# Expert tiles loaded as rows and turned by TensorE, with more result slots and a rearranged end, in a graph-network and mixture-of-experts kernel

## The diff under test

- A tile is loaded by a plain DMA as 256 rows into `XW` (4 slots). TensorE turns it with four 128x128 transposes into one half of PSUM bank 3 (`turn`), two tiles ahead of its matmuls and up to eight ahead near the end (`turns_after`). The turned tile is copied to `XTf` by ScalarE while tiles are narrow (`x_copy`) and by VectorE while they are wide.
- There are sixteen result slots `Y` and `XS` in place of eight; loads wait on other semaphores.
- The loop over tiles is written out wholly.
- The moves of the last group go one piece in each tile from tile 14.
- VectorE's split of the hidden product (`hidden_lo`) stands behind the first pair sum from tile 62 on; results are summed and stored in another order, the last block's store is cut in two, and ScalarE's queue issues the last load.
- At the start, the four subtractions of the identity from `adjN` go from GpSimd to VectorE, one sigmoid stands later in ScalarE's order, and one evacuation earlier.

```diff
 WIDE = 2 * UNROLL
-LOOP = 5 * UNROLL
+RING = 2 * UNROLL
+NW = 4
+NS = 10
+LEAD = 2
+MORE = range(50, 62, 2)
 FIRST_SUM = 62
...
+        XW = sb("XW", [P, NW, 2, D], U32)
...
             return a.rearrange(pattern, **k)
-        XS = carve(UNROLL * 2 * 2 * REST, U32, "p (r a w) -> p r a w", r=UNROLL, a=2)
+        XS = carve(RING * 2 * 2 * REST, U32, "p (r a w) -> p r a w", r=RING, a=2)
         XSf = XS.bitcast(F32)
...
         Hh = carve(2 * 2 * HC * SLOT, F16, "p (r h c s) -> p r h c s", r=2, h=2, c=HC)
-        Y = xu[:].rearrange("p (r a d) -> p r a d", r=NY, a=2)
+        Y2 = [w[:].rearrange("p (r a d) -> p r a d", r=NY, a=2) for w in (xu, ylast)]
+        def Y(t):
+            return Y2[t // NY % 2][:, t % NY]
         sums_old = 2 * (NB * NC // OB) * (NG - 2) // NG
...
         def table_bank(part):
-            return psR[0:1, TAB:512] if part == 0 else ps[0:1, 3, :]
+            return psR[0:1, TAB:512] if part == 0 else ps[0:1, 3, SLOT:512]
+        psX = ps[:, 3, 0:SLOT].bitcast(F16).rearrange("p (h s) -> p h s", h=2)
+        def turns_after(t):
+            first, end = (min(a + LEAD + sum(n <= a for n in MORE) + 1, NTILES) for a in (t - 1, t))
+            return range(first, end)
         S = {}
...
         out_rows = out[0:TOKENS, :].rearrange("(t p) d -> p t d", p=P)
-        def y_free(t, u):
-            return 32 * (t // NY) if isinstance(t, int) else 32 // NY * (t - u % NY)
-        def landed(t, u):
-            return 16 * (t // UNROLL + 1) if isinstance(t, int) else 16 // UNROLL * (t - u) + 16
-        def tiles_loop(eng, early, front, back, between, late=lambda t, u: None, sums=lambda n: None):
+        def tiles_loop(eng, early, front, back, between, late=lambda t, u: None, sums=lambda n: None, sums_end=lambda n: None):
...
             def step(t, u):
-                if not isinstance(t, int) or t + 2 < NTILES:
+                if t + 2 < NTILES:
                     front(t + 2, (u + 2) % UNROLL)
-                back(t, u)
-                if not isinstance(t, int) or t + 2 < NTILES:
+                if t >= FIRST_SUM:
+                    sums(t - FIRST_SUM)
+                if t < FIRST_SUM:
+                    back(t, u)
+                if t + 2 < NTILES:
                     late(t + 2, (u + 2) % UNROLL)
-                if not isinstance(t, int) or t + 3 < NTILES:
+                if t >= FIRST_SUM:
+                    back(t, u)
+                    sums_end(t - FIRST_SUM)
+                if t + 3 < NTILES:
                     early(t + 3, (u + 3) % UNROLL)
-            end = OLD // UNROLL * UNROLL
-            for t in range(WIDE, LOOP):
+            for t in range(WIDE, NTILES):
                 between(t)
                 step(t, t % UNROLL)
-            with eng.Fori(LOOP, end, UNROLL) as t0:
-                for u in range(UNROLL):
-                    step(t0 + u, u)
-            for t in range(end, NTILES):
-                step(t, t % UNROLL)
-                if t >= FIRST_SUM:
-                    sums(t - FIRST_SUM)
         def narrow(t):
...
             return t - (WIDE - 1)
+        def load_y(eng, b):
+            eng.dma_start(yin[b], ybuf[b * YB:(b + 1) * YB, :].rearrange("(p i k) d -> p i k d", i=OB, k=2)).then_inc(s(f"y_in{b}"), 16)
+        def results(eng, tiles):
+            for n in range(RING):
+                eng.wait_ge(s(f"put{n}"), 32 * ((tiles + RING - 1 - n) // RING))
         block = ctx.enter_context(nc.Block())
...
                     r = sp.value_load(tabi[0:1, 0, t:t + 1], min_val=0, max_val=ROWS - SLOT)
-                    if t >= UNROLL:
-                        sp.wait_ge(s("h_done2"), t - UNROLL + 1)
-                    sp.dma_start_transpose(XTf[:, u], slots.bitcast(F16)[bass.ds(r, SLOT), 0:2 * D]).then_inc(s(f"xt{u}"), 16)
-                    if t >= UNROLL:
-                        sp.wait_ge(s(f"put{u % NY}"), 32 * ((t - UNROLL) // NY + 1))
-                    sp.dma_start(XS[:, u], slots[bass.ds(r, SLOT), D:].rearrange("(a p) w -> p a w", a=2)).then_inc(s(f"xs{u}"), 16)
+                    if t >= NW:
+                        sp.wait_ge(s("turned"), t - NW + 1)
+                    sp.dma_start(XW[:, t % NW], slots[bass.ds(r, SLOT), 0:D].rearrange("(a p) w -> p a w", a=2)).then_inc(s(f"xw{t % NW}"), 16)
+                    if t >= NS:
+                        sp.wait_ge(s("y_ready"), t - NS + 1)
+                    if t >= RING:
+                        sp.wait_ge(s(f"put{t % RING}"), 32 * (t // RING))
+                    sp.dma_start(XS[:, t % RING], slots[bass.ds(r, SLOT), D:].rearrange("(a p) w -> p a w", a=2)).then_inc(s(f"xs{t % NS}"), 16)
             sp.wait_ge(s("table"), 1)
...
             old_blocks = blocks * (NG - 2) // NG
-            def load_y(b):
-                sp.dma_start(yin[b], ybuf[b * YB:(b + 1) * YB, :].rearrange("(p i k) d -> p i k d", i=OB, k=2)).then_inc(s(f"y_in{b}"), 16)
-            def results(tiles):
-                for n in range(NY):
-                    sp.wait_ge(s(f"put{n}"), 32 * ((tiles + NY - 1 - n) // NY))
             def store(b):
...
                 sp.dma_start(out_rows[:, b * OB:(b + 1) * OB, :], X[:, b * OB:(b + 1) * OB, :]).then_inc(s("out_st"), 16)
+            def store_half(n):
+                sp.wait_ge(s("combined"), n + 1)
+                rows = slice(n * OB // 2, (n + 1) * OB // 2)
+                sp.dma_start(out_rows[:, rows, :], X[:, rows, :]).then_inc(s("out_st"), 16)
             load_tiles(STARTS[2], OLD + UNROLL)
-            results(OLD)
+            results(sp, OLD)
             for n in range(NTILES - OLD - UNROLL):
...
                 if n < old_blocks:
-                    load_y(n)
-            results(SIX)
-            load_y(old_blocks)
-            store(0)
-            store(1)
-            results(NTILES)
-            load_y(old_blocks + 1)
-            for b in range(2, blocks):
+                    load_y(sp, n)
+            results(sp, SIX)
+            load_y(sp, old_blocks)
+            for b in range(blocks - 1):
                 store(b)
-            sp.wait_ge(s("out_st"), 16 * blocks)
+            store_half(2 * blocks - 2)
+            store_half(2 * blocks - 1)
+            sp.wait_ge(s("out_st"), 16 * (blocks + 1))
         @block.gpsimd
         def _(pool):
...
-            pool.wait_ge(s("in_n"), 32)
-            for k in range(NC):
-                blk = adjN[:, k, k * P:(k + 1) * P]
-                ins = nc.gpsimd.tensor_tensor(blk, blk, ident32, ALU.subtract)
-            ins.then_inc(s("n_full"), 1)
...
             def ln1_rstd(b, q):
...
                     nc.gpsimd.indirect_dma_start(
-                        out=ybuf, out_offset=bass.IndirectOffsetOnAxis(ap=XS[:, u, a, 0:1], axis=0),
-                        in_=Y[:, u % NY, a, :], in_offset=None).then_inc(s(f"put{u % NY}"), 16)
+                        out=ybuf, out_offset=bass.IndirectOffsetOnAxis(ap=XS[:, t % RING, a, 0:1], axis=0),
+                        in_=Y(t)[:, a, :], in_offset=None).then_inc(s(f"put{t % RING}"), 16)
             first_move = 14
...
                     route(NG - 1)
-                if t >= first_move and (t - first_move) % 2 == 0:
-                    n = (t - first_move) // 2
-                    group_moves(NG - 1, n, n + 1)
+                if t >= first_move:
+                    group_moves(NG - 1, t - first_move, t - first_move + 1)
                 put_tile(t)
...
             nc.scalar.activation(sig, alf, ACT.Sigmoid).then_inc(s("sig"), 1)
-            act.wait_ge(s("in_n"), 32)
-            nc.scalar.activation(sigc[:], alfc[:], ACT.Sigmoid).then_inc(s("sig"), 1)
             def ln1_norm(b, q):
...
                 copy(B[:, 0, 0, k], adjT[:, k]).then_inc(s("a_hi"), 1)
+            act.wait_ge(s("in_n"), 32)
+            nc.scalar.activation(sigc[:], alfc[:], ACT.Sigmoid).then_inc(s("sig"), 1)
             act.wait_ge(s("n_scale"), 1)
...
             ins.then_inc(s("a_hi"), 1)
-            ln1_norm(0, 0)
-            ln1_hi(0, 0)
             def power_hi(j, i):
...
                 copy(B[:, j, 0, i], ps[:, 4 + i, :], p2(SA[j + 1] - SA[1] - SA[j])).then_inc(s("pow_hi"), 1)
-            for i in range(NC):
+            power_hi(1, 0)
+            ln1_norm(0, 0)
+            ln1_hi(0, 0)
+            for i in range(1, NC):
                 power_hi(1, i)
...
                     expo(NG - 1)
+            def x_copy(t):
+                act.wait_ge(s("turned"), t + 1)
+                if t >= UNROLL:
+                    act.wait_ge(s("h_done2"), t - UNROLL + 1)
+                copy(XTf[:, t % UNROLL], psX).then_inc(s("xt_copied"), 1)
             def silu(t, u):
...
                     nc.scalar.activation(sil[:, q], banks(u)[:, :, 0:SLOT], ACT.Silu, scale=p2(-SW)).then_inc(s("sil"), 1)
+                if narrow(t):
+                    for n in turns_after(t):
+                        x_copy(n)
             def hidden_hi(t, u):
                 act.wait_ge(s("h_whole"), wide_count(t))
```

(148 more changed lines are left out.)

## What the kernel has to compute

```python
def gnn(x, adj, alpha_train, w, d, fc_in_w, fc_in_b):       # x: (16, 512, 128)
    h = jnp.einsum('bnd,ed->bne', x, fc_in_w) + fc_in_b
    alph = jax.nn.sigmoid(alpha_train)[:, None]
    w_eff = w * jnp.clip(d, 0.0, 1.0) @ w.T
    def euler_step(h, _):
        ax = jnp.einsum('nm,bmd->bnd', adj, h)
        return h + (alph * 0.5 * (ax - h) + h @ w_eff - h + x) / 8, None
    return jax.lax.scan(euler_step, h, None, length=8)[0]

def ffn(x, router_w, w1, w2, w3):
    flat = x.reshape(-1, 128)
    probs = softmax(flat @ router_w.T)
    top, idx = jax.lax.top_k(probs, 2)
    gates = sum_over_k(top / (sum(top) + 1e-9) * one_hot(idx, 8))
    h = silu(jnp.einsum('nc,ehc->neh', flat, w1)) * jnp.einsum('nc,ehc->neh', flat, w3)
    return jnp.einsum('ne,nec->nc', gates, jnp.einsum('neh,ech->nec', h, w2))

x = x + gnn(layernorm(x), ...)
x = x + ffn(layernorm(x), ...)
```

## Where the time went without the edit

| | |
|---|---|
| time, median of 3 runs | 616.86 us (616.79 to 618.22) |
| profiled execution: its time, its span | 618.42 us, 616.6 us |
| mean granted TensorE clock | 0.964 |
| PE busy | 549.7 us (89%), 5061 matmuls |
| PEld (weight loads) busy | 408.4 us (66%) |
| DVE busy | 415.7 us (67%) |
| ACT busy | 349.1 us (57%) |
| POOL busy | 319.4 us (52%) |
| chain that ended last | PE 52%, DVE 13%, POOL 12%, ACT 8%, issue 5%, DMA 5%, SPq 3% |
| DMA packets | 88129, of which 63925 under 512 B; 55.03 MB |

### Its profile

The page is one execution under the profiler, slowest core; times in us unless marked ns, Lnnn a source line. Parts: engine busy times, 40 slices in busy tenths (PEclk is TensorE's granted clock), DMA queues, the critical chain, the costliest instruction groups (busy, mean ns, idle before and its releaser), DMA issues.

```text
span 616.6 us, 15503 instructions
## 1 busy us (share of the span) xinstructions
PE 549.7 (89%) x5061; PEld 408.4 (66%) x5062; DVE 415.7 (67%) x1297; ACT 349.1 (57%) x765; POOL 319.4 (52%) x364
## 2 busy tenths in 40 slices
PE   5699999898999999999998988999999599999840
PEld 2355575665757676575766977888888488888730
DVE  4696456877767777686785866866666265656775
ACT  2434238556384655547454499766676276667650
POOL 3201002275484747648471687777777365666440
PEclk9799999999999999999998999999999699999975
DMA  6452000411010101101012433455344444439949
GB/s 212 137 194 89 5 1 1 159 35 37 20 42 29 33 29 36 39 24 43 28 43 50 86 76 81 94 106 92 90 91 119 95 91 99 88 85 264 298 158 272
DMA packets 88129, 55.03 MB, mean 89 GB/s; under 512 B 63925, under 2 KB 80821, under 8 KB 86634
## 3 DMA queue, kind: packets, MB, share of 16 engines
q1 hardware_dynamic: 79418, 35.80, 24.2%
q0 software_dynamic: 8640, 18.30, 10.2%
HBM read 22.28 MB, written 24.58 MB: 76 GB/s over the span
## 4 chain that ended last, share of the span: by engine, by line
PE 52%; DVE 13%; POOL 12%; ACT 8%; issue 5%; DMA 5%; SPq 3%; POOLq 0%; DVEq 0%; ACTq 0%
PE ps L1493 12%; PE ps L1494 12%; PE ps L1495 12%; POOL slots L548 6%; PE ps L1743 5%; PE ps L1745 5%; PE ps L1744 5%; POOL ybuf L604 2%; ACT B L629 2%; POOL rstd L569 2%; DVE B L1450 2%; DVE ps L1447 2%; ACT xr L690 2%; DMA alfc<-in_alpha 1%; DMA ylast<-ybuf 1%
## 5 line engine op out<-in xcount | busy, mean ns | idle before, releaser
L548 POOL DMA_INDIRECT slots<-pay,idx x128 | 129.7, 1013 | 97.4 <-DVE idx L1145 63.3
L604 POOL DMA_INDIRECT ybuf<-xu,B x142 | 137.3, 967 | 76.4 <-ACT xu L827 44.2
L1743 PE MATMUL ps<-B,W 128*128 128x256 f16 x426 | 117.9, 277 | 23.2 <-DMA B<-slots 10.7
L1745 PE MATMUL ps<-B,W 128*128 128x256 f16 x426 | 117.6, 276 | 0.0
L1744 PE MATMUL ps<-B,W 128*128 128x256 f16 x426 | 117.5, 276 | 0.0
L1450 DVE TENSOR_TENSOR B<-ps,B 128x768 f16<-128x768 f32 x55 | 52.6, 957 | 48.5 <-ACT B L629 42.4
L1493 PE MATMUL ps<-W,B 128*128 x426 | 78.0, 221 | 3.5 <-ACT xu L827 3.5
L1494 PE MATMUL ps<-W,B 128*128 x426 | 77.9, 222 | 0.0
L1495 PE MATMUL ps<-W,B 128*128 x426 | 77.7, 221 | 0.0
L1447 DVE SCALAR_TENSOR_TENSOR ps<-ps,stage 128x768 f32<-128x768 f32 x55 | 53.0, 964 | 25.0 <-ACT stage L813 23.6
L629 ACT ACTIVATE B<-ps 128x768 f16<-128x768 f32 (+1 forms) x63 | 49.4, 783 | 31.1 <-DVE ps L1447 15.6
(11 more groups left out here) (258 smaller groups left out, 1394.8 us busy)
## 6 DMA issues: line engine op xcount, KB each, us to landing
X<-in_x SPq DMA_DIRECT2D x8, 512.0 KB, 4.0
out_rows<-X SPq DMA_DIRECT2D x8, 512.0 KB
stage<-in_w_t SPq DMA_DIRECT2D x2, 1364.0 KB
ybuf<-xu,B POOLq DMA_INDIRECT x142
slots<-pay,idx POOLq DMA_INDIRECT x128, 2.4
B<-slots SPq DMA_TRANSPOSE x71
B<-slots SPq DMA_DIRECT2D x71, 9.0 KB
slots<-in_pad SPq DMA_DIRECT2D x8, 137.0 KB
```

The source lines that it names most:

```text
L548: nc.gpsimd.indirect_dma_start(out=slots, out_offset=bass.IndirectOffsetOnAxis(ap=places[:, k, tt:tt + 1], axis=0), in_=rows[:, tt, :], in ...
L604: nc.gpsimd.indirect_dma_start(out=ybuf, out_offset=bass.IndirectOffsetOnAxis(ap=XS[:, u, a, 0:1], axis=0), in_=Y[:, u % NY, a, :], in_off ...
L1743: mm(o, hi, XTf[:, u, 0], start=True, stop=False)
L1745: ins = mm(o, lo, XTf[:, u, 0], start=False, stop=True)
```

## A guess before measuring

TensorE was taken as the bound up to about 320 us and in the wide expert tiles. Terms 2.4 + 12 + 5 + 4 - 10 - 4 gave a gain of 9: 607.5 us, 598 to 619 in 8 of 10 cases.

## On the chip

Change in run time: +6.2%.

The changed kernel took 655.45 us (median of 4 runs, 654.67 to 656.36) against 617.2 us before: ratio 1.0618, 95% interval 1.0598 to 1.0638, slower by 38 us. The span of the profiled execution is 654.6 us, the mean granted clock 0.956.

The account below looks back on a forecast made before the run.

Parts of the forecast that it names:

- The start, four subtractions moved from GpSimd to VectorE: Start of the kernel: four subtractions taking 3.42 us on GpSimd take an estimated 1 us on VectorE, gain 2.4 us.
- The stall of the transposing loads goes: Expert stage: TensorE's 10.7 us wait for transposing loads, 7.9 at once, goes: gain 10, plus about 2 of reduced clock.
- Sixteen result slots and earlier moves remove TensorE's wait for loads: Expert stage: sixteen slots and the last group's moves in consecutive tiles should remove the load wait, gain 10 us.
- Its rival: Expert stage: wait moves to tile copies before matmuls, 12 us not won, turns cost full price: about 621 us; slower 0.13.
- Turns cost 10 in the wide tiles: Roughly 46 wide tiles limited by TensorE: four added turns cost 0.22 us per tile, loss 10 us.
- Narrow tiles, loss 4: The 16 narrow tiles: copy out of PSUM on busy ScalarE costs some 0.5 us per tile, partly hidden, loss 4 us.
- VectorE's wait for ScalarE's copy in the last ten tiles, filled with a sum: Last ten tiles: a sum placed into VectorE's 0.82 us wait per tile gains 0.5 us a tile, 5 us.
- The tail, with stores no longer held behind the last load: The 17 us tail: stores no longer held behind the last load, and a halved last store, gain 4 us.

Follow-up runs that it names:

- the kernel without ring and drain: Changed kernel with all tile loads issued before the old results are waited for, and sixteen semaphores in place of ten for the gate loads: 624.69 us.

## Review

### Why the forecast of a faster kernel was wrong

**The main cause.** The changed kernel lost 34.8 of its 38 us in seven tiles, 54 to 61 (22.2 us before, 56.9 after), most of it in a ring of waits made by two orders and in one long wait ahead of it. A turn is the group of four transposes that brings a loaded tile into the form its matmuls need. On TensorE the turn of tile t stood ahead of the second product of tile t-10, since turns run up to eight tiles ahead there. On SyncE the rows of tile t stood behind the gate load of tile t-1 (the second, small load of a tile, for its gates and target rows), which waited for the result of tile t-11, and behind a 1 MB load of results. So each of three tiles ran through scaling, gate load, 1 MB load, row load (4.7 us) and turn one after the other, 10 us a tile where 3.2 is usual; and ahead of it one drain of 15.2 us, because the rows of tile 64 stood behind the wait for the old results, and those of tile 65 behind a 1 MB load too, while both turns stood ahead of the second product of tile 56. TensorE's clock, granted at 1.00 before the drain, stood at 0.70 in the mean over 550 to 600 us, as TensorE began again at half speed behind each of the longer waits: from 578 to 582, 588 to 592 and 598 to 602 us the granted clock was 0.50, behind waits of 3.2, 4.4 and 4.4 us (matmuls of 256 columns then came 0.21 us apart, 0.11 before the drain). Of the 34.8 us TensorE's waits for rows are 23.8; two turns in one step cost about 3.4 (25.6 us for these tiles in the kernel without ring and drain, 22.2 before); the rest, about 7.6, is the remainder, and what the clock has of it was not measured apart.

Four runs show it from both ends. With all row loads issued ahead of the old results the kernel took 634.5 us; with the gate load's wait for the result of ten tiles back replaced by one for the scatter of sixteen tiles back, 639.4 us; with both, 624.7 us; with turns only two tiles ahead, SyncE untouched and the pairs of results summed in SBUF, 615.1 us, in which row loads landed up to 8.2 us after issue and no turn waited. The Trainium skill, "DMA: Bandwidth & Descriptors", section "Queues, rings and completion order", says that each DMA engine takes a ring's descriptors in order; the trace agrees as far as it goes: rows issued 1.2 us behind a 1 MB load took 4.7 us to land, 2.3 in the median. But that queueing alone isn't the cause, as the run with the replaced wait shows: the 1 MB loads stayed in place and the 10 us steps fell to 6.8, 3.3 and 3.3 us.

**The steps of the forecast, one by one.**

- *The start, four subtractions moved from GpSimd to VectorE, gain 2.4:* right. The chain holds 0.81 us for the four on VectorE in place of 3.42 us on GpSimd, and the first result came 2.2 us earlier (0.9 to 2.2 in the profiles of the other kernels with this start).
- *The stall of the transposing loads goes, gain 12 (10 of wait, 2 of clock):* right in kind, 10.1 measured: the one step of 13.4 us, tile 37 to 38, became 3.3 us.
- *Sixteen result slots and earlier moves remove TensorE's wait for loads:* this is the step that failed. The old wait went, but the sum had no term for waits for the new loads, and these came to 23.8 us against 10.7 before. The forecast added durations and counted sixteen slots and earlier moves as more room, and did not set the places of the turns in TensorE's order against the places of the loads in SyncE's. Its rival, a slower kernel through a moved wait, named the copies of turned tiles and 621 us; the wait moved to the row loads and cost far more, 655 us.
- *Turns cost 10 in the wide tiles:* the price of four is 0.22 us as forecast, but the tiles did not grow by it evenly. Tiles 16 to 37 lost 6.9 us (0.33 each), 2.9 of it in the two steps in which TensorE also forms a part of the tile table, which now waits for the copy of a turned tile (0.9 us in one of them). Tiles 47 to 61 lost only 0.3 us in all with turns two ahead, as TensorE's pause at the end of a step shrank by as much, from 0.28 to 0.06 us in the mean. With TensorE's load of the register with the expert's number put back in its old place the pause was 0.16 us and these tiles took 46.3 us in place of 45.2 (the whole kernel 615.7 against 615.1). So the moved register load pays for less than half of the turns there, and what pays for the rest stays open. In the changed kernel the pairs of turns in one step cost another 6.0 us between tiles 47 and 54: the second turn waits 0.7 us for the copy of the first, and the step takes 4.8 in place of 3.2 us. The forecast had no such term.
- *Narrow tiles, loss 4:* 5.4 us measured, 3.7 to 5.2 in the profiles of the five kernels with the same narrow tiles; ScalarE was busy 19.44 of 20 us from 360 to 380 us, 18.57 before. The higher values hold one step of 4.2 us in place of 2.9, in which the granted clock fell to 0.50.
- *VectorE's wait for ScalarE's copy in the last ten tiles, filled with a sum, gain 5:* 1.7 us in the changed kernel and 1.0 with turns two ahead (31.4 us for tiles 61 to 70, 32.4 before). The copy was overlapped as forecast (3.3 and 3.6 us a step in place of 4.0), but only four steps had taken 4.0 us before, not ten, and the first ones came slower, 4.4 us in place of 3.1 for tile 62.
- *The tail, with stores no longer held behind the last load, gain 4:* 1.9 us (18.3 us from the last result to the end, 20.1 before).

Without the ring and without paired turns, at 615.1 us, the change is worth 0.3%, not the 1.5% forecast: the stall's 10.1 us are given back by tiles 0 to 37, which lost 11.9 there (144.5 us, 132.6 before).

### What to carry to other kernels

Before adding up durations, write down for each engine and queue in which order it must take its instructions, and look for a path from a load's issue back to something that stands behind that load's consumer: a prefetch that runs further ahead on the consumer than the producer is allowed to run turns into a wait in every step. Look with care where loads of another kind are mixed into the same queue, and where a semaphore ring is shorter than the lookahead. A deeper lookahead needs waits of the loads that reach at least as far back: here sixteen tiles in place of ten took the steps of 10 us down to 6.8, 3.3 and 3.3 us.

### What the runs showed of the hardware that was not expected

Four 128x128 transposes among the matmuls of a wide tile take 0.22 us of TensorE's time (0.055 each), but a tile grew by only 0.02 us between tiles 47 and 61 with turns two ahead (45.24 less 44.95 us, over 14 tiles), and by 0.10 us with TensorE's register load put back in its old place (46.29 us). TensorE's pause at the end of a step, from the start of the last second-product matmul to that of the next tile's first, was 0.28 us in the mean before, 0.06 us with turns two ahead and 0.16 us with the register load put back.
